# Two sets of TensorE transposes in a conditioned sequence model replaced by VectorE block transposes and SBUF transfers

### What is the reference?

```python
xn = _layernorm(x, norm_scale, norm_bias)
q, k, v = xn @ Wq + bq, xn @ Wk + bk, xn @ Wv + bv
k = jnp.where(mask, -jnp.inf, k)
v = jnp.where(mask, 0.0, v)
...                                            # 16 heads of 32 features
q = jax.nn.softmax(q, axis=-1)                 # over the features of a head
k = jax.nn.softmax(k, axis=2)                  # over the 512 rows
attn = jnp.einsum('bhse,bhsd->bhed', k, v)
y = jnp.einsum('bhtd,bhed->bhte', q, attn)
...
h = _layernorm(y, film_norm_scale, film_norm_bias) * (1.0 + scale[:, None, :]) + shift[:, None, :]
return x + jax.nn.silu(h) @ film_out_W + film_out_b
```

```python
x_ssm = _ln(_ln(x, norm1_g, norm1_b) * (1.0 + scale[:, None, :]) + shift[:, None, :], norm2_g, norm2_b)
mx = jnp.einsum('bsd,ed->bse', x_ssm, Wx) + bx
...
```

### Which lines change?

In the linear layers the blocks T (from the second batch of a layer on) and TK leave TensorE. VectorE transposes the normed rows, and the K that it has divided by its sums, in blocks of 32 by 32 (`turn_x`, `turn_k`); 16 transfers from SBUF to SBUF then put the blocks in their places (`move_x`, `move_k`). ScalarE applies the norm's weight and bias from SBUF in place of PSUM. The division of K stands right behind K's exponentials, ahead of the drain of Q, in both layers; layer 1 had it in the drain of A before. The columns of K's weight and bias are reordered on the host so that K's blocks come out in rows. In the input pass the same is done with the normed rows from the second batch on; ScalarE's scaling of the next batch stands behind the sixth `mx` product, and VectorE drains the batch before only after it has turned the rows.

```diff
-        plan = [("V", 4, "dve"), ("TK", 4, "act"), ("TQ", 4, "act"), ("A", 4, "dve"), ("Y", 4, "dve"),
-                ("T", 4, "act"), ("K", 4, "dve"), ("TY", 4, "act"), ("Q", 4, "dve"), ("O", 4, "dve")]
+        plan = [("V", 4, "dve"), ("TQ", 4, "act"), ("A", 4, "dve"), ("Y", 4, "dve"),
+                ("K", 4, "dve"), ("TY", 4, "act"), ("Q", 4, "dve"), ("O", 4, "dve")]
...
+                def move_x(b):
+                    sp.wait_ge(x_turned, (b + 1) * TT)
+                    for i in range(4):
+                        for q in range(4):
+                            sp.dma_start(xn[q * 32:(q + 1) * 32, :, i * P:(i + 1) * P],
+                                         x_blocks[i * 32:(i + 1) * 32, q, :, :, :].rearrange("c k t r -> c k (t r)")
+                                         ).then_inc(x_moved, 16)
+                def move_k(b):
+                    sp.wait_ge(k_turned, (b + 2) * DT)
...
+                            sp.dma_start(k_tm[q * 32:(q + 1) * 32, :, i * P:(i + 1) * P],
+                                         k_blocks[i * 32:(i + 1) * 32, q, :, :, :].rearrange("c t r m -> c t (r m)")
+                                         ).then_inc(k_moved, 16)
...
                         load(b + 2, j)
+                        move_x(b)
+                        move_k(b)
                     sp.wait_ge(out_ready, (b + 1) * TT)
...
                 def next_norms(b):
+                    act.wait_ge(x_moved, (b + 1) * 256)
+                    act.wait_ge(psum_full, st.full(b, "V", TT - 1))
                     for k in range(DT):
-                        drain(b, "T", k, xn_t[:, k, :], ACT.Identity, scale=col(NW, k), bias=col(NB, k))
+                        act.activation(xn_t[:, k, :].rearrange("p (t i r) -> p t i r", t=TT, i=4),
+                                       xn[:, k, :].rearrange("p (i t r) -> p t i r", t=TT, i=4), ACT.Identity,
+                                       scale=col(NW, k), bias=col(NB, k)).then_inc(xn_t_ready, 1)
...
                 def next_k(b):
-                    pe.wait_ge(xn_ready, (b + 2) * TT)
-                    transposes(pe, b, "T", xn)
-                    pe.wait_ge(*wait_drained(b, "T", DT - 1))
...
+                    pe.wait_ge(xn_t_ready, (b + 2) * DT)
                     project_t(pe, b, "K", wk)
...
-                        pe.wait_ge(k_norm_ready if layer == 0 else k_exp_ready, (b + 1) * DT)
-                        transposes(pe, b, "TK", k_t)
                         pe.wait_ge(q_exp_ready, (b + 1) * TT)
                         transposes(pe, b, "TQ", q_tm)
                         pe.wait_ge(v_ready, (b + 1) * TT)
-                        pe.wait_ge(*wait_drained(b, "TK", TT - 1))
+                        pe.wait_ge(k_moved, (b + 1) * 256)
...
+                def turn_x(b):
+                    for t in range(TT):
+                        dve.wait_ge(xn_ready, b * TT + t + 1)
+                        dve.transpose(x_blocks[:, :, :, t, :].rearrange("p q k r -> p k q r"), xn[:, t, :]
+                                      ).then_inc(x_turned, 1)
+                def turn_k(b):
+                    dve.wait_ge(k_exp_ready, (b + 2) * DT)
+                    dve.reciprocal(k_sum[:, :], k_sum[:, :]).then_inc(rk_ready, 1)
...
+                    for k in range(DT):
+                        dve.tensor_scalar(k_t[:, k, :], k_t[:, k, :], k_sum[:, k:k + 1], None, ALU.mult
+                                          ).then_inc(k_norm_ready, 1)
...
+                    for k in range(DT):
+                        dve.transpose(k_blocks[:, :, :, :, k].rearrange("p q t r -> p t q r"), k_t[:, k, :]
+                                      ).then_inc(k_turned, 1)
...
                     norms(b + 1, pair + j, 1 - j)
-                    if linear:
-                        dve.wait_ge(k_exp_ready, (b + 1) * DT)
-                        dve.reciprocal(k_sum[:, :], k_sum[:, :]).then_inc(rk_ready, 1)
...
+                    if not last:
+                        turn_x(b + 1)
                     for t in range(TT):
                         dve.wait_ge(psum_full, st.full(b, "V", t))
...
                         next_k(b)
+                        turn_k(b)
                         next_q(b)
```

The input pass:

```diff
                     if b + 2 < B:
                         load(b + 2)
+                    if b + 1 < B:
+                        move_blocks(b + 1)
...
                         if m == 6 and b == B - 1:
                             c_rows(b)
+                        if m == 5 and b + 1 < B:
+                            scaled(b + 1)
...
                         dve.bn_aggr(mv2[:, t, :], stats2[:, t, :]).then_inc(mv2_ready, 1)
-                    if b >= 1:
-                        drains(b - 1)
                     dve.wait_ge(rstd2_ready, b + 1)
...
+                    for t in range(TT):
+                        dve.wait_ge(xn_ready, b * TT + t + 1)
+                        dve.transpose(turned[:, :, :, t, :].rearrange("p j k r -> p k j r"), xn[j][:, t, :]
+                                      ).then_inc(blocks_turned, 1)
+                    drains(b - 1)
                 drains(B - 1)
```

More of the change, by code:

```diff
@@ L462, in attention_layer @@
             k_tm, q_tm, y = (sb(n, [P, TT, D]) for n in ("k_tm", "q_tm", "y"))
+            x_blocks = sb("x_blocks", [P, 4, DT, TT, 32])
+            k_blocks = sb("k_blocks", [P, 4, TT, 32, DT])
             h_t = sb("h_t", [P, DT, T])
@@ L490, in attention_layer @@
         pt_full, pt_ready, pv_done, y_drained = sem("pt_full"), sem("pt_ready"), sem("pv_done"), sem("y_drained")
+        x_turned, x_moved, k_turned, k_moved = sem("x_turned"), sem("x_moved"), sem("k_turned"), sem("k_moved")
+        xn_t_ready = sem("xn_t_ready")
         def wait_bank(pe, b, name, k):
@@ L680, in _ @@
                     sp.dma_start(scan["half"][:, :], d["half_ident"]).then_inc(scan["const_loaded"], 16)
+                def move_x(b):
[7 more added lines that the diff above has]
+                    sp.wait_ge(k_turned, (b + 2) * DT)
+                    if not isinstance(b, int) or b >= 0:
+                        sp.wait_ge(psum_full, st.full(b, "A", DT - 1))
+                    for i in range(4):
+                        for q in range(4):
+                            sp.dma_start(k_tm[q * 32:(q + 1) * 32, :, i * P:(i + 1) * P],
+                                         k_blocks[i * 32:(i + 1) * 32, q, :, :, :].rearrange("c t r m -> c t (r m)")
+                                         ).then_inc(k_moved, 16)
                 def body(b, pair, j, more):
@@ L692, in body @@
                                  ).then_inc(x_stored[j], 16)
+                move_k(-1)
                 with sp.Fori(0, B // 2 - 1) as pair:
@@ L696, in _ @@
                         body(pair * 2 + j, pair, j, True)
+                move_x(B - 2)
                 sp.wait_ge(xb_ready, B - 1)
@@ L703, in _ @@
                                  ).then_inc(w_ready[i], 16)
+                    if name == "K":
+                        move_k(B - 2)
                 for j in range(2):
@@ L756, in drain, with first_norms @@
                     act.activation(out, bank_of(name, k)[:, :], func, **kw).then_inc(drained["act"], 1)
+                def first_norms():
+                    for k in range(DT):
+                        act.wait_ge(psum_full, st.full(-1, "Y", k))
+                        act.activation(xn_t[:, k, :], bank_of("Y", k)[:, :], ACT.Identity, scale=col(NW, k), bias=col(NB, k)
+                                       ).then_inc(xn_t_ready, 1)
                 def next_norms(b):
+                    act.wait_ge(x_moved, (b + 1) * 256)
+                    act.sem_inc(passed, 1)
+                    act.wait_ge(psum_full, st.full(b, "V", TT - 1))
                     for k in range(DT):
-                        drain(b, "T", k, xn_t[:, k, :], ACT.Identity, scale=col(NW, k), bias=col(NB, k))
+                        act.activation(xn_t[:, k, :].rearrange("p (t i r) -> p t i r", t=TT, i=4),
+                                       xn[:, k, :].rearrange("p (i t r) -> p t i r", t=TT, i=4), ACT.Identity,
+                                       scale=col(NW, k), bias=col(NB, k)).then_inc(xn_t_ready, 1)
                 def next_k(b):
@@ L783, in body @@
                     if linear:
-                        for t in range(TT):
-                            drain(b, "TK", t, k_tm[:, t, :], ACT.Copy)
                         for k in range(DT):
@@ L789, in body @@
                         attention_act(act, b)
-                    if last:
-                        absent(st, act, drained["act"], "act", b, "T", 2)
-                    else:
+                    if not last:
                         next_norms(b)
@@ L805, in body @@
                         next_q(b)
-                first = [i[0] for i in plan].index("T")
+                first = [i[0] for i in plan].index("K")
                 absent(st, act, drained["act"], "act", -1, plan[0][0], first)
-                next_norms(-1)
```

(97 more changed lines are left out.)

### Where does the old version spend its time?

How to read it: one execution, slowest core, us unless ns; L and a number is a source line. 1 busy time by engine, 2 the same in 40 slices (tenths; PEclk the granted TensorE clock), 3 DMA queues, 4 the chain that set the end, 5 groups by cost and what they waited for, 6 DMA issues and landing times. The chain is left out here.

```text
span 5679.5 us, 136465 instructions
## 1 busy us (share of the span) xinstructions
PE 5410.8 (95%) x58478; PEld 3262.1 (57%) x58478; DVE 4209.2 (74%) x5904; ACT 2919.1 (51%) x4944; POOL 2906.6 (51%) x956
## 2 busy tenths in 40 slices
PE   8999989998999999978989999999999999999998
PEld 3555545554455555544445566666666666666665
DVE  1456545554466666673349999999999999999996
ACT  0122212222455555551247776777777677677774
POOL 0000000000000000003449999999999999999997
PEclk9999999999999999998999999999999999999999
DMA  6200021001000000004431111112111121201211
GB/s 237 80 34 33 32 71 34 31 29 65 11 1 20 17 21 17 21 20 164 167 120 50 52 34 62 65 60 69 54 43 55 60 67 54 73 24 62 65 59 33
DMA packets 146330, 321.90 MB, mean 57 GB/s; under 512 B 27721, under 2 KB 28362, under 8 KB 135514
## 3 DMA queue, kind: packets, MB, share of 16 engines
q1 hardware_dynamic: 142866, 308.25, 16.1%
q10 hardware_dynamic: 2896, 5.34, 0.3%
HBM read 238.66 MB, written 74.89 MB: 55 GB/s over the span
## 5 line engine op out<-in xcount | busy, mean ns | idle before, releaser
L2070 POOL TENSOR_TENSOR sc_state<-sc_state,sc_c_rows 128x2048 f32<-128x2048 f32 x512 | 2330.2, 4564 | 122.8 <-DVE sc_state L2381 121.4
L2381 DVE TENSOR_TENSOR_SCAN sc_state<-sc_decay,wide 128x512 f32<-128x512 f32 x2048 | 2335.2, 1198 | 28.0 <-PE wide L2240 20.8
L2240 PEld LDWEIGHTS wide<-sc_diag,sc_du_t 64*64 64x64 f32 x32768 | 1048.0, 133 | 527.0 <-issue 344.0
L2240 PE MATMUL wide<-sc_diag,sc_du_t 64*64 64x128 f32 x32768 | 1218.9, 272 | 19.9 <-DVE sc_state L2381 19.7
L2256 PE MATMUL wide<-sc_state,half 64*64 64x512 f32 x8192 | 1199.5, 592 | 7.5 <-POOL sc_state L2070 7.0
L2174 ACT ACTIVATE sc_decay<-sc_delta,neg_a 128x512 f32<-128x512 f32 x1024 | 723.6, 719 | 448.7 <-DVE sc_state L2381 443.6
L2174 ACT ACTIVATE sc_decay<-sc_delta_x,neg_a 128x512 f32<-128x512 f32 x1024 | 710.1, 717 | 286.7 <-DVE sc_state L2381 282.5
L2256 PEld LDWEIGHTS wide<-sc_state,half 64*64 64x64 f32 x8192 | 405.8, 133 | 168.6 <-issue 127.5
L1491 DVE CUSTOM_DVE_ANT_0 l_prob<-wide,l_mask_add 128x512 f32<-128x512 f32 x512 | 339.6, 682 | 211.6 <-PE wide L1323 211.4
L1232 ACT ACTIVATE l_prob<-l_prob,l_s_max 128x512 f32<-128x512 f32 x512 | 366.0, 716 | 250.4 <-DVE l_s_max L1491 250.4
L2213 PE MATMUL wide<-set 128*128 128x512 f32 x1024 | 476.2, 608 | 0.0
(11 more groups left out here) (244 smaller groups left out, 6912.6 us busy)
## 6 DMA issues: line engine op xcount, KB each, us to landing
sc_c_rows<-c_d SPq DMA_DIRECT2D x64, 1024.0 KB, 4.8
set<-wz_tiles SPq DMA_DIRECT2D x128, 256.0 KB, 2.7
x<-ahead_out SPq DMA_DIRECT2D x24, 1024.0 KB, 4.8
ahead_x_wk<-x SPq DMA_DIRECT2D x16, 1024.0 KB, 5.7
sc_mx<-mx_d SPq DMA_DIRECT2D x64, 256.0 KB, 2.7
mx_d<-fr_mx SPq DMA_DIRECT2D x14, 1024.0 KB, 4.4
pro_wc<-in_wcT SPq DMA_DIRECT2D x4, 2048.0 KB, 19.2
xn_d<-fr_xn_t SPq DMA_DIRECT2D x8, 1024.0 KB, 4.2
```

The lines of the kernel that those rows point to most:

```text
L2070: pool.tensor_tensor(state[quad % STATES][:, :, :], state[quad % STATES][:, :, :], c_rows[(r * 4 + q) % ROWS][:, :, :], ALU.mult).then_inc ...
L2240: last = pe.matmul(to[cols_to, k, :, :], du_t[slot % 2][rows, k, of * 64:(of + 1) * 64], diag[r % 2][rows, c, k, :, :], start=True, stop=True)
L2381: dve.tensor_tensor_scan(state[quad % STATES][:, step % 4, order], decay[step % DECAYS][:, order], pair[:, i, order], 0.0, ALU.mult, ALU.a ...
```

### What were the times without the change?

| | |
|---|---|
| time before, median of 3 runs | 5686.29 us (5682.64 to 5688.5) |
| the profiled execution: time, span | 5681.6 us, 5679.5 us |
| busy share of the span: TensorE, VectorE, ScalarE, GpSimd | 95%, 74%, 51%, 51% |
| granted TensorE clock, mean | 0.989 |
| 910 to 980 us (layer 1): busy TensorE, VectorE, ScalarE, GpSimd | 67.75, 40.50, 17.49, 7.04 of 70 us |
| layers 0 and 1 | about 140 to 1380 us of the span |
| input pass | about 2560 to 2830 us of the span |

### What was predicted before the run?

TensorE was taken to set the pace in the linear layers; 50 us (T) + 8 (TK) + 24 (input pass) - 8 (K's turn) = 74 us saved, so 5612 us, with 5575 to 5675 holding it 8 times in 10.

### Did it help?

Change in run time: -1.0%.

| | before | after |
|---|---|---|
| median of 4 runs | 5687.4 us (5682.64 to 5688.97) | 5628.06 us (5627.47 to 5632.59) |
| ratio, 95% interval | | 0.9899 (0.9882 to 0.9916) |
| span of the profiled execution | 5679.5 us | 5630.5 us |
| layers 0 and 1, first transpose of layer 0 to that of layer 2 | 1198.8 us | 1164.0 us |
| input pass, first `dlt` product to the last | 274.7 us | 257.1 us |

The kernel became 59 us faster; the two profiled executions lie 49 us apart, which the interval of the ratio (48 to 67 us) still holds. Of these 49 us the linear layers give 34.8 us and the input pass 17.6 us; the rest, -3 us, lies between the stages. By TensorE's rows of the kernel before, layers 0 and 1 run from 199.5 to 1398.3 us and the `dlt` products from 2598.3 to 2873.0 us, later than the table of stages ahead of the change says.

What follows compares the result with a forecast made beforehand.

Steps and rivals of the forecast that it cites:

- T, the transposes of the normed rows: Linear layers, TensorE: removing these transposes and K's wait for ScalarE's drain saves 3.55 us, 14 times: 50 us.
- TK, the transposes of K: Linear layers, TensorE: 1.75 us removed, but A needs V's tiles from VectorE, so 0.5 us gained 16 times: 8 us.
- The 8 us that K's turn was to cost at the start of each layer: Linear layers: turning K holds back Q's drain some 10 us, without slack at each layer's start: 8 us taken off.
- The input pass, 24 us: Input pass, TensorE: 3.8 us saved seven times, 27 us, counted as 24 because transfers there queue behind stores.
- The transfers, "7 to 9 us": Linear layers, DMA queue: 1 MB per turn in 16 transfers of 512-byte pieces lands in an estimated 7 to 9 us.
- The slack that was counted on: Linear layers: moved rows land near 19 to 20 us, ScalarE needs 3 us more, K wants them near 24.
- The way to the slower side: Linear layers: transfers cost over 1 us each, K waits some 8 us in 14 batches, near 5730 us; slower 0.16.

### Why was the prediction right in its time, and which terms failed?

The prediction was 5612 us (5575 to 5675), the time 5628.06 us: faster, as forecast, by 59 us in place of 74 us. **The main cause of the gain is that the transposes of the normed rows left TensorE, which sets the pace**: with them alone put back, the two linear layers took 1190.5 us, against 1142.5 us for the change with VectorE's loop written out. Neither of these kernels has the stall told below, so the 48.0 us between them are the price of those transposes. The input pass gave 17.6 us more by the trace. Two effects had no term in the sum and worked against each other: a stall at the jumps of VectorE's loop took 21.5 us, and dividing K at another place gave, by the rows, some 13 us in layer 0. That the time still came within 16 us of the forecast is in part luck. In the layers, 34.8 us shorter in all, the runs give 48.0 us for these transposes, 8.3 us for K's transposes and the moved division together, and -21.5 us for the stall.

- *T, the transposes of the normed rows, 50 us (14 times 3.55 us).* Right: 48.0 us.
- *TK, the transposes of K, "A will hardly start more than 0.5 us earlier: 16 times, 8 us".* This is the step that failed: it priced the four block transposes as work on VectorE, and not as instructions of its loop. With both turns in it that loop is 316 instructions long, against 270 to 278 before, and at each of its jumps back VectorE stood 3.2 to 3.6 us with nothing to wait for, against 0.6 us. In those batches V's drain ended late and A started 2.5 us later than before (19.70 us after V in the third batch of layer 1), so the layers needed 1164.0 us where the change with TK left on TensorE needs 1144.9 us. Two runs show that it is the loop: written out, with no other change, the kernel took 5611.8 us and the stall was gone; a loop with TK on TensorE, padded from 298 to 324 instructions with fills of an unused tile, got the stall back and went from 5610.3 to 5619.9 us.
- *The 8 us that K's turn was to cost at the start of each layer.* About right, and so is TK's 8 us where there is no stall. With the loop written out, TK's removal cost 7.6 us up to the second V of each layer and gave 10.0 us from there on, against the kernel with TK on TensorE: 2.4 us in all (1142.5 for 1144.9 us, single executions). Most of the loss lies in the first batch of a layer, where A waits 3.1 us for V's drain.
- *The division of K, which had no term.* Before the change VectorE divided K in layer 0 between its norms and V's drain, and TK waited for that:

```profile
380.51 13.90 PE L538 MATMUL wide<-ahead_w,l_xn_t 128*128 128x512 f32 x32
394.99 1.96 PE L520 MATMUL wide<-ident,l_k_t 128*128 128x128 f32 x16 [0.59 <-DVE l_k_t L965]
...
400.05 3.83 PE L852 MATMUL wide<-l_k_tm,l_v_tm 128*128 128x128 f32 x32
```

```profile
388.93 5.93 DVE L965 TENSOR_SCALAR l_k_t<-l_k_t,l_k_sum 128x512 f32<-128x512 f32 x4
```

  In the first seven batches of layer 0 A started 18.4 to 19.5 us after V, in layer 1 17.2 us. With the division moved and TK still on TensorE it started 17.2 to 17.3 us after V in both layers. These seven batches gained 13 us in that way, which the prediction missed because it read its rows in layer 1 and counted them for both layers; no run moved the division alone. It also makes a number look better than it is: with the transposes of the rows put back, so that of the linear layers only TK and the division had changed, they became 8.3 us shorter (1190.5 for 1198.8 us), as if TK had given its 8 us; but from the first V of a layer to its last, layer 0 gained 10.2 us and layer 1 lost 3.2 us.
- *Why a late VectorE costs so much there.* A needs V's four tiles, and GpSimd's residual, an instruction of 4.51 us, holds VectorE's tensor_scalar until 13 us after V's start. TK used to cover the end of that chain. Its 1.75 us could bring little from the start: with the loop written out and TK gone the kernel took 5611.8 us, with TK on TensorE 5610.3 us, no difference that the runs resolve. The Trainium skill ("SBUF — State Buffer", section "Who interferes with whom") says of a VectorE instruction in a mode that takes both of its port pairs that whoever issues first, VectorE or GpSimd, gets the pair they share for the whole instruction, and the other fully blocks. This trace agrees: a tensor_scalar that takes 0.49 us beside no such instruction began after GpSimd's (row below; 992.26 to 996.77 us), took 3.81 us, and ended 0.29 us behind it.

```profile
992.26 4.51 POOL L730 TENSOR_TENSOR ahead_out<-l_x,l_rows 128x2048 f32<-128x2048 f32 x1 [2.13 <-DVE ahead_xn_wq L925]
```

- *The clock, which no term had.* After A's waits of over 4 us TensorE ran the next products slower: 5.17 to 6.51 us for A's products in the four batches with a stall, against 3.83 us (granted clock 0.76 in the 5 us behind the wait of 4.06 us). From V to V these four batches took 17.9 us less with the loop written out: waits of 4.1 to 4.3 us became 0.51 us, and the products lost their 7 us of delay, of which a part was caught up behind them. That is most of the 21.5 us that writing the loop out gave in the layers (1164.0 to 1142.5 us); 2.0 us more lie in the first batch of layer 0, where A's products took 3.83 us in place of 6.45 us.
- *The input pass, 24 us.* Nearly right: 17.6 us by the trace, 22 us by the run with the pass as before (5649.9 us). Each later batch is 3.9 us shorter, as read from the rows (3.8 us), but in the second batch TensorE waits 8.0 us for the moved rows, and its first product there takes 5.86 us in place of 3.60 us.
- *The transfers, "7 to 9 us" for 1 MB in 16 pieces.* Too low: 12.0 us, of which issuing them takes 10.33 us. The slack that was counted on swallowed nearly all of it: K waited 5.9 us for the rows over both layers.
- *The way to the slower side (the small transfers cost over 1 us each, and K waits 8 us per batch).* It did not come: an issue takes 0.6 us and K waited 1.6 us at most.

What stays open: whether the length of the loop decides, or how its instructions lie where VectorE fetches them from. Loops of 270, 278, 298 and 300 instructions paid 0.6 us per jump, those of 316 and 324 paid 3.1 to 3.6 us; no run moved a loop without changing its length.

### What carries over to other kernels?

Work taken off the bottleneck engine pays only up to the next producer that the following step waits for: read from the trace when that producer ends, since a block that fits into its shadow is nearly free (here K's transposes, under V's drain: 2.4 us for both layers). A change that moves an instruction on its way has a price for that move too, and rows of one layer don't give it for another layer. When a change adds instructions to an engine's loop, look after it at the first instruction behind the jump; a gap with no releaser there that was not there before is a price of the loop itself, and writing that engine's loop out takes it away. Two changes that each gain alone should also be timed together, and the parts of one change apart: here the better kernel was the change without one half of it.

### What did the runs show of the hardware?

- A jump back in VectorE's loop cost 0.6 us in loops of 270 to 300 instructions and 3.1 to 3.6 us in loops of 316 and 324. In the stretch of layer 0 one of the instruction queues moved 0.06 MB before, 0.16 MB after, 0.15 MB in the padded loop and 0.10 MB with the loop written out. In the kernel after and in the padded loop one packet of that queue, 8 KB, lies in each of the four stalls, starting 1.0 to 1.4 us behind the jump; in the kernel before, and in those with K's or the rows' transposes back on TensorE, none lies near a jump back. The Trainium skill ("Runtime: NRT & Kernel Launch", section "Instruction fetch mechanics") says that a taken branch whose target is not in the current two pages of instructions forces a fetch of the target page before execution goes on. The trace agrees with a fetch behind the jump; but the page gives two pages as 512 instructions for most engines, and all these loops are shorter, so the rule alone doesn't tell 300 from 316.
- Where TensorE had stood for 4.06 us, its granted clock fell in the stretch around that wait and the products behind it, and they ran slower. The rows are stretches of the kernel after: their length, the busy times of PE, PEld, DVE, ACT and POOL, the granted clock (0.84 in the first), the DMA share and GB/s.

```profile
981.00:984.00 3.00, 0.37 (x1) 0.38 (x2) 2.71 (x6) 0.00 (x0) 0.00 (x0) 0.84 0.41 105
984.00:989.00 5.00, 4.80 (x32) 4.61 (x31) 3.02 (x8) 0.00 (x0) 0.00 (x0) 0.76 0.37 94
989.00:994.00 5.00, 4.65 (x35) 4.18 (x36) 2.94 (x6) 2.94 (x4) 0.00 (x0) 1.00 0.00 0
...
2610.00:2613.00 3.00, 2.78 (x4) 1.23 (x5) 3.00 (x6) 1.32 (x3) 0.00 (x0) 0.50 0.51 195
```

  (The first three rows lie in layer 1, the last in the input pass.) Means between 0.5 and 1 are stretches in which the clock stood at both of its levels, 1.2 and 2.4 GHz; in the last row, behind the wait of 7.99 us in the input pass, it stood at the lower one throughout. The wait alone doesn't decide: with the loop written out, A's products took 3.83 us behind a wait of 3.09 us in the first batch of layer 0 (granted clock 1.00), and 6.59 us behind one of 3.10 us in that of layer 1 (0.56); no run shows why.
- A transfer of 64 KB from SBUF to SBUF took 0.60 us to issue (593 to 663 ns in the batch shown) and 2.1 us to land, so 16 of them in one queue are bound by the issue, at 10.33 us for 1 MB; one transfer of 1 MB lands in 4.6 us.
- VectorE's block transpose of 128x512 took 0.68 us with its output in runs of 32 elements, and 1.08 us with its output in steps of four elements.
